# One of the sixteen C products of each scan chunk on VectorE instead of GpSimd

### What does this kernel compute?

```python
def _selective_scan(u, delta, A, Bm, Cm, Dp, delta_bias):
    delta = jax.nn.softplus(delta + delta_bias[None, :, None])
    ...
    def step(h, inp):
        u_i, d_i, b_i, c_i = inp
        dA = jnp.exp(d_i[..., None] * A)
        h = h * dA + (d_i * u_i)[..., None] * b_i[:, None, :]
        y = jnp.einsum('gdn,gn->gd', h, c_i)
        return (h, y)
    ...
    return jnp.moveaxis(ys, 0, 2) + u * Dp[None, :, None]
```

### What does the change do?

VectorE multiplies group 10 of each chunk (`OWN`) with its C rows, right behind the two scans of that group, and signals on a semaphore of its own; GpSimd does the other 15. All who counted GpSimd's products now wait for both counts. The core of the diff:

```diff
--- before.py
+++ after.py
@@ -38,6 +38,7 @@
 E64, HID, TOP = 64, 512, 8
 OUT = (P, HP)
 EG = 4
+OWN = 10
 KEEP_AT = (2, 3), (3, 3)
 TURN_AT = 1
 LOWEST = -3.4028234663852886e38
@@ -204,6 +205,7 @@
         b_filled = scan_sem("b_times_du")
         dg_loaded = [scan_sem(f"b_diagonals{x}") for x in range(NP)]
         a_ready, scan_done = scan_sem("decay_ready"), scan_sem("scan_done")
+        own_done = scan_sem("g_done_by_dve")
         g_done, ysum_done, evac = scan_sem("g_done"), scan_sem("ysum_done"), scan_sem("y_kept")
         carried = scan_sem("carry_saved")
         c_ready = [scan_sem(f"c_loaded{x}") for x in range(NCP)]
@@ -321,9 +323,22 @@
             nx = its[st.it + ahead] if st.it + ahead < ITS else None
             return nx if nx and nx.opens else None
 
+        def by_dve_until(i):
+            return (i + GROUPS - OWN) // GROUPS
+
+        def weighed(e, i):
+            e.wait_ge(g_done, i + 1 - by_dve_until(i))
+            if by_dve_until(i):
+                e.wait_ge(own_done, by_dve_until(i))
+
         def b_tile(i, j):
             x = BK + 2 * (i % NBG)
             return ps[:, x:x + 2, :].rearrange("p r (t j) -> p j (r t)", j=2)[:, j]
+
+        def product_of(st, i):
+            x = 2 * (i // 4 % NCP)
+            c = turned(Cs[:, x:x + 2, :]) if st.turn_b else Cs[:, x:x + 2, :]
+            return G[:, 2 * (i % NGS):2 * (i % NGS) + 2, :], H[:, 2 * (i % NHS):2 * (i % NHS) + 2, :], c
 
         class Pe:
             def __init__(s, e):
@@ -428,7 +443,7 @@
                 seeded = ly == 0 or st.k
                 if qq == 0 and seeded:
                     s.seed(st, h)
-                e.wait_ge(g_done, i + 2)
+                weighed(e, i + 1)
                 for j in range(2):
                     for u in range(2):
                         w = e.matmul(ps[HP * u:HP * u + HP, Y0 + h, :], pair[:, :], G[:, 2 * ((i + u) % NGS) + j, :],
@@ -620,7 +635,7 @@
                 if x == 0:
                     e.wait_ge(b_filled, i + 1)
                 if x == 0 and i >= NHS:
-                    e.wait_ge(g_done, i - NHS + 1)
+                    e.wait_ge(g_done, i - NHS + 1 - by_dve_until(i - NHS))
                     if s.saved(i - NHS):
                         e.wait_ge(carried, s.saved(i - NHS))
                 first = zero[:, :]
@@ -629,6 +644,17 @@
                 b = b_tile(i, x)
                 e.tensor_tensor_scan(H[:, 2 * (i % NHS) + x, :], a_ring[i % NAG][:, x], turned(b) if st.turn_b else b, first,
                                      ALU.mult, ALU.add).then_inc(scan_done, 1)
+
+
+            def weigh(s, st):
+                e, i = s.e, st.it * GROUPS + OWN
+                g = i // 4
+                e.wait_ge(c_ready[g % NCP], 32 * (g // NCP + 1))
+                e.wait_ge(scan_done, 2 * i + 2)
+                if i >= NGS:
+                    e.wait_ge(ysum_done, (i - NGS) // 2 + 1)
+                to, src, c = product_of(st, i)
+                e.tensor_tensor(to, src, c, ALU.mult).then_inc(own_done, 1)
 
 
             def saved(s, i):
@@ -644,6 +670,8 @@
                     for n in range(GROUPS):
                         s.scan(ly, st, n, 0)
                         s.scan(ly, st, n, 1)
+                        if n == OWN:
+                            s.weigh(st)
                         if opened and n == 8:
                             s.softplus_max(opened)
                         if opened and n == 9:
@@ -685,10 +713,8 @@
                 e.wait_ge(scan_done, 2 * i + 2)
                 if i >= NGS:
                     e.wait_ge(ysum_done, (i - NGS) // 2 + 1)
-                c = Cs[:, 2 * (g % NCP):2 * (g % NCP) + 2, :]
-                c = turned(c) if st.turn_b else c
-                e.tensor_tensor(G[:, 2 * (i % NGS):2 * (i % NGS) + 2, :], H[:, 2 * (i % NHS):2 * (i % NHS) + 2, :],
-                                c, ALU.mult).then_inc(g_done, 1)
+                to, src, c = product_of(st, i)
+                e.tensor_tensor(to, src, c, ALU.mult).then_inc(g_done, 1)
 
             def run(s, ly):
                 its = plan(ly)
@@ -698,7 +724,8 @@
                     nx = its[st.it + 1] if st.it + 1 < ITS else None
                     opened = coming(its, st, 1)
                     for n in range(GROUPS):
-                        s.weigh(st, n)
+                        if n != OWN:
+                            s.weigh(st, n)
                         if opened and n == 5:
                             s.small(opened)
                         if nx and n == 9:
@@ -713,7 +740,7 @@
                 e, p = s.e, st.p
                 e.wait_ge(cr_done, p + 1)
                 if p >= 3:
-                    e.wait_ge(g_done, GROUPS * (st.it - 2 * (K if ly == 0 else 1)))
+                    weighed(e, GROUPS * (st.it - 2 * (K if ly == 0 else 1)) - 1)
                 for r in range(2):
                     e.dma_start(cdram[p % 3].rearrange("n (r j t) -> n r j t", r=2, j=4)[:, r],
                                 crs[CR * r:CR * r + NS, p % 2, :].rearrange("p (j t) -> p j t", j=4)).then_inc(c_sent, 16)
@@ -724,7 +751,7 @@
                 if qq == 0 and st.opens:
                     e.wait_ge(c_sent, 32 * (st.p + 1))
                 if g >= NCP:
-                    e.wait_ge(g_done, 4 * (g - NCP) + 4)
+                    weighed(e, 4 * (g - NCP) + 3)
                 x = g % NCP
                 for u in range(2):
                     e.dma_start(Cs[HP * u:HP * u + HP, 2 * x:2 * x + 2, :],
```

### What did one profiled run look like?

How to read it: one execution, slowest core, us unless ns; L and a number is a source line. 1 busy time by engine, 2 the same in 40 slices (tenths; PEclk the granted TensorE clock), 3 DMA queues, 4 the chain that set the end, 5 groups by cost and what they waited for, 6 DMA issues and landing times. The chain is left out here.

```text
span 4597.2 us, 114841 instructions; the slowest of 8 cores (4566.9 to 4597.2 us)
## 1 busy us (share of the span) xinstructions
PE 3778.8 (82%) x49466; PEld 1962.9 (43%) x49466; DVE 3628.5 (79%) x3743; ACT 3121.9 (68%) x4194; POOL 2756.1 (60%) x1278
## 2 busy tenths in 40 slices
PE   4888888888888679999989888877777777776677
PEld 1455545544553245555555545433332332333424
DVE  4799999999996669999999999967877777774141
ACT  4566666666665556667667677657999999995242
POOL 4899999999995369999999999930000000000000
PEclk8899999999999779999999999999999999997777
DMA  3233244233231066666656666710000000002615
GB/s 68 76 82 76 57 81 82 54 81 80 58 80 42 19 114 112 136 122 118 135 116 124 134 112 130 130 39 1 1 1 1 1 1 1 1 1 97 228 42 161
DMA packets 330563, 344.42 MB, mean 75 GB/s; under 512 B 184356, under 2 KB 195510, under 8 KB 329416
## 3 DMA queue, kind: packets, MB, share of 16 engines
q1 hardware_dynamic: 330056, 337.08, 33.1%
HBM read 285.11 MB, written 9.96 MB: 64 GB/s over the span
## 5 line engine op out<-in xcount | busy, mean ns | idle before, releaser
L690 POOL TENSOR_TENSOR arena<-xT,arena 128x1024 f32<-128x1024 f32 x1024 | 2391.3, 2387 | 89.4 <-DVE xT L630 83.5
L630 DVE TENSOR_TENSOR_SCAN xT<-arena,ps 128x512 f32<-128x512 f32 x1792 | 2134.6, 1258 | 152.6 <-issue 91.7
L556 ACT ACTIVATE arena<-arena,na 128x512 f32<-128x512 f32 x2048 | 1363.5, 710 | 160.5 <-DVE xT L630 96.8
L400 PE MATMUL ps<-arena 64*64 64x128 f32 x32768 | 1123.2, 277 | 182.4 <-DVE xT L630 159.0
L400 PEld LDWEIGHTS ps<-arena 64*64 64x64 f32 x32768 | 904.3, 134 | 689.3 <-DVE xT L630 356.2
L434 PE MATMUL ps<-arena,pair 128*64 128x512 f32 x4096 | 1016.2, 618 | 105.0 <-POOL arena L690 103.9
L1358 POOL TENSOR_SCALAR_AFFINE_SELECT arena<-arena 128x128 f32<-128x128 f32 x32 | 21.5, 671 | 1120.1 <-ACT arena L1274 1120.1
L534 ACT ACTIVATE arena<-xT 128x2 f32<-128x2 f32 x896 | 182.8, 204 | 733.8 <-DVE xT L630 732.2
L1282 ACT ACTIVATE arena<-arena 128x6144 f32<-128x6144 f32 (+15 forms) x128 | 620.4, 4879 | 17.5 <-DVE arena L1308 17.5
L1308 DVE TENSOR_SCALAR arena<-VY,arena 128x2048 f32<-128x2048 f32 (+15 forms) x512 | 456.4, 946 | 121.6 <-PE ps L1245 116.1
L434 PEld LDWEIGHTS ps<-arena,pair 128*64 128x64 f32 x4096 | 252.7, 138 | 578.6 <-issue 405.4
(11 more groups left out here) (206 smaller groups left out, 3024.2 us busy)
## 6 DMA issues: line engine op xcount, KB each, us to landing
arena<-c_rows_dram SPq DMA_DIRECT2D x512, 256.0 KB, 4.1
arena<-b_diagonals_dram SPq DMA_DIRECT2D x160, 512.0 KB, 6.2
arena<-arena SPq DMA_DIRECT2D x160, 256.0 KB, 7.0
arena<-in_u_dram SPq DMA_DIRECT2D x39, 1024.0 KB, 14.5
VY<-in_u_dram SPq DMA_DIRECT2D x9, 1024.0 KB, 14.6
arena<-in_u_dram SPq DMA_DIRECT2D x13, 512.0 KB, 12.0
b_diagonals_dram<-arena SPq DMA_DIRECT2D x2, 2048.0 KB, 11.3
xT<-in_xT_dram SPq DMA_DIRECT2D x2, 1024.0 KB, 8.5
```

What stands on the lines that cost most here:

```text
L400: m = e.matmul(ps[HP * u:HP * u + HP, bank + r, P * tb:P * tb + P], duT[HP * r:HP * r + HP, st.it % 2, tb, HP * g:HP * g + HP], dg[HP * r: ...
L556: e.activation(a_ring[j // 2 % NAG][:, x], turned(d) if st.turn_b else d, ACT.Exp, scale=w["na"][:, st.kw, g, q:q + 1]).then_inc(a_ready, 1)
L630: e.tensor_tensor_scan(H[:, 2 * (i % NHS) + x, :], a_ring[i % NAG][:, x], turned(b) if st.turn_b else b, first, ALU.mult, ALU.add).then_in ...
L690: e.tensor_tensor(G[:, 2 * (i % NGS):2 * (i % NGS) + 2, :], H[:, 2 * (i % NHS):2 * (i % NHS) + 2, :], c, ALU.mult).then_inc(g_done, 1)
```

### How long did it take before?

| | before |
|---|---|
| median of 3 runs | 4644.83 us (4640.0 to 4744.42) |
| profiled execution | 4598.93 us, span 4597.2 us |
| cores | 4566.9 to 4597.2 us, granted clock 0.931 to 0.940 |
| VectorE busy | 3628.5 us, 79% |
| GpSimd busy | 2756.1 us, 60% |
| ScalarE busy | 3121.9 us, 68% |
| TensorE busy | 3778.8 us, 82% |

### What was expected?

GpSimd bounds the scans before, VectorE after. Closing all gaps would save 1.2 and 1.9 us a chunk, 99 us; 0.7 and 1.0 us were allowed, 54 us: 4645 - 54 = 4591 us, range 4548 to 4648.

### Faster or slower?

The edit cost 1.6% of the run time.

The changed kernel took 4711.01 us (median of 4 runs, 4684.99 to 4747.99) against 4667.28 us for the kernel before in the same comparison (4640.0 to 4744.42): a ratio of 1.0159, 95% interval 1.0095 to 1.0223. On its profiled execution the slowest core's span is 4683.3 us (all cores 4646.8 to 4683.3), with granted clocks of 0.928 to 0.938; the profiled execution of the kernel before has 4597.2 us, a ratio of 1.0187, and each of the eight cores is longer than it was. In some executions of every kernel here the cores of one half of the chip ran at a lower clock and the time was longer, so the ratios and their intervals are taken from the faster executions alone (the two medians above would give 1.0094), and the profiles of the last two experiments, where cores 4 to 7 ran so, are read on cores 0 to 3.

The account below looks back on a forecast made before the run.

Parts of the forecast that it names:

- GpSimd sets the pace of the scans before the change: Scan stages: GpSimd is the pace-setter, idle 5.2 of 600 us in the first layer, with chunks of 40.7 us.
- two sizes for the relieved GpSimd: Scan chunks: with 2.33 us of product taken away, GpSimd needs about 38.3 us (first layer) and 39.9 us (second).
- The product's price on VectorE, 1.22 us: Scan chunks: the moved product, all in SBUF, costs VectorE 1.22 us, like the nearest operation of its shape.
- VectorE's gaps close because GpSimd catches up: Scan chunks: VectorE's gaps from GpSimd's lag shrink, leaving chunks 0.7 us (first layer) and 1.0 us (second) shorter.
- The way to the other side: Scan chunks: VectorE's gaps stay and the product costs 1.4 us there, giving 10 us more, 4655 us.

Follow-up runs that it names:

- the last two experiments: The changed kernel with group 10's product made by no engine (4613.33 us, ratio 0.9896), and with group 13 instead of group 10 on VectorE (4779.73 us).

### Why was the prediction wrong?

**The main cause.** The scans run in 64 chunks, 32 in each layer, and each chunk has one product moved from GpSimd to VectorE. That product reads both of its inputs from SBUF while GpSimd, almost never idle in these stages, reads SBUF as well, and the two take turns by whole operations. The product took 2.2 us on average over the slowest core's span (2.2 to 2.4 us on all cores) instead of the 1.22 us forecast, and in the first layer VectorE is by then the engine that sets the pace, with 17.7/14.25 = 1.2 us of idle time a chunk left. With nothing changed but the second operand, read from PSUM instead of SBUF (other data, so that y was not right, but as many elements), the product took 1.22 us all 64 times and the kernel 0.9983 times the time of the kernel before, where the changed kernel takes 1.0159 times. The difference, 1.8% or about 80 us, is what the second SBUF input cost (each ratio is known to about half a per cent; the profiled executions of the two kernels differ by 55 us in the median of cores 0 to 3 and by 82 us in that of cores 4 to 7); the products' lengths alone account for 1.0 to 1.15 us in each of 64 chunks, 64 to 74 us. The Trainium skill, page "SBUF — State Buffer", section "Who interferes with whom", states that "A DVE instruction with two SBUF inputs contends with a GpSimd instruction that reads SBUF". The Trainium skill's same page, section "Terms", says that the loser is blocked for the other's whole instruction. The trace agrees: 1.22 us alone or with one input in PSUM; beside a GpSimd operation of 1.55 us that began with it, 2.64 us.

**GpSimd sets the pace of the scans before the change: right.** It was idle for 5.2 us of the 600 us from 800 to 1400 us, in the first layer, where after the change it waits 32.9 us for scans. (The forecast's two sizes for the relieved GpSimd, 38.3 and 39.9 us a chunk, are not taken in the same way: without its idle time, as in the second, the first is 38.0. Nothing else hangs on it.)

**The product's price on VectorE, 1.22 us: wrong, and this step gave the sign.** I took it from the one operation of that shape and placement in the trace, a multiplication in the stage behind the scans. GpSimd is idle for 116.6 us on end while that row's first eight operations run, in the trace of before as well as after, so the row shows an uncontended price. The row was right, its conditions were not those of the place where it was used, and the trace of before showed as much. What it could not show was the price with GpSimd busy: all that VectorE did among the scans (scans, softplus) had one of its inputs in PSUM and ran at its full rate beside GpSimd.

**VectorE's gaps close because GpSimd catches up: right in part in the first layer, wrong in the second.** I let the chunks become 0.7 and 1.0 us shorter with a product of 1.22 us, so I let 1.9 and 2.2 us of gaps close. With the product's second input in PSUM VectorE's idle time (over the chunks of a stretch of 600 or 800 us, core 0) fell from 34.5/14.75 = 2.3 us to 16.3/14.8 = 1.1 us a chunk in the first layer, and from 58.3/18.5 = 3.2 us to 38.5/18.3 = 2.1 us in the second. That is 1.2 and 1.1 us, just what the product costs: the net is zero, as its ratio of 0.9983 says. With that product made on no engine the kernel took 0.9896 times the time before (interval 0.9814 to 0.9978), about 1% less and not the 1.2% that I had forecast with it. That gain lies in the first layer, where a chunk went from 40.8 to 40.1 us (mean of cores 0 to 3, over 1200 us); in the second, 43.2 us before and 43.5 us without the product, the relief of GpSimd closed nothing, and the uncontended product (43.4 us) only filled time in which VectorE had been idle anyway. What stays of the second layer's gaps is partly TensorE's: it fills the scans' input tiles (B times delta times u) behind sums in program order, and the same pause of 1.26 us stood in its chunks with and without the relief. What makes the other gaps stays open.

**The two together.** The forecast was 54 us less than before, and the ratio of 1.0159 is 74 us more, 128 us apart. By these figures the product's price is 64 to 74 us of it, and the gaps that did not close, 0.7 and 1.1 us a chunk, are 58 us.

**The way to the other side (the gaps stay, the product costs 1.4 us, 4655 us): its sum does not follow from its terms, and its terms were not what happened.** Gaps that stay and 1.4 us more work on the engine that sets the pace make each of 64 chunks 1.4 us longer, about 90 us and not the 10 us that I wrote. Measured were 74 us, by another mixture: with the uncontended product the gaps shrank by 1.2 and 1.1 us a chunk, and the contended product took 2.2 us and not 1.4. That the corrected sum comes near the measured time is luck.

### What carries over to other kernels?

Before you move a two-input operation from GpSimd to VectorE, or back, look where its inputs lie: with both in SBUF and the other engine busy reading SBUF, it costs its own time plus the rest of the other's running operation, or the other engine pays in its place. Take the price of an operation from a row whose neighbours are as busy as they will be in the new place. And ask of each idle stretch on the engine that will take the work what ends it: a gap that a third engine's program order makes does not close when the first engine is relieved.

### What did the runs show of the hardware that was not expected?

- VectorE's multiplication of 128x1024 f32 with both inputs in SBUF took 1224 ns with GpSimd idle and 2219 ns on average with it busy (up to 5.1 us). Where it did not come first, it ended 1.08 to 1.09 us after the end of a GpSimd operation, in all 473 such cases on eight cores; where it came first, it took 1.22 to 1.23 us and the GpSimd operation beside it 2.25 to 2.63 us in place of 1.3 to 1.7 (23 cases). With one input in PSUM it took 1220 to 1223 ns with GpSimd just as busy.
- Both sides pay. GpSimd's 128x512 multiplication went from 1.43 us to 1.87 us (slowest core) beside the product, and back to 1.43 us when the product read from PSUM (core 0). With the product at group 13 it was GpSimd's products that paid: 525.4/219 = 2.40 us net each, where they took 522.4/222 = 2.35 us beside the product from PSUM (800 to 1400 us, core 0).
- VectorE's scans, with one input in PSUM, kept their 1256 to 1261 ns in every kernel.
